# Expert tiles that start from earlier counts: ranked experts, weight splits between tiles, and a reordered last block

## The chip, the cores and the metric

The kernel runs on one core of a Trainium2 chip. The metric is device time in microseconds (us), of one execution; a version is judged by the median of several runs. A profiled execution has a time of its own, and all rows below come from one such execution.

## The reference

One pre-normalised layer over 8192 tokens (4 sequences of 2048) of width 512, in float32. The first half mixes the 16 heads of each token among themselves; the second sends each token through 2 of 8 experts.

```
x = x + attn(layernorm(x))          # Q, K, V = x @ W + b, heads of 32
                                    # scores over the 16 heads of one token, softmax, times V, then Wo and bo
h = layernorm(x)
gate = softmax(h @ Wg)              # 8 experts
top_w, top_idx = top 2 of gate, top_w normalised to sum 1
x = x + sum over the 2 chosen experts of top_w * (h @ We[expert])
```

Every product is needed in nearly full float32. The kernel gets it by splitting both factors into a high part (fp32r) and the rest, and adding three products (`PRODUCTS`).

## The kernel before

**The mixing stage.** The tokens are handled in 16 blocks of 512 (`NB`). In iteration b the engines project block b+1 to Q, K and V, attend block b in two halves (u = 0, 1), and route block b-1: layer norm, gate products (`logits`), top two (`choose`), a count of how many rows each expert has so far (`count_chosen` on PE, `find_places` on DVE) and eight indirect DMAs from POOL that write the normalised rows into a scratch tensor `xs` grouped by expert (`dispatch`). The running count of each expert is `base`. In the last iteration (b = 15, `final_iteration`) there is nothing left to project: block 15 is attended while block 14 is routed, and block 15 itself is routed later, between the first expert tiles.

**The expert stage.** `xs` is worked off in tiles of 128 rows of one expert, 135 tiles in all. For a tile, SP loads 260 KB of rows (`load_x`, a ring of 6 buffers), PE transposes them (`transpose`, issued two tiles ahead), ACT copies the high part and DVE subtracts the low part (`split`), PE multiplies with the expert's weights (12 products, L1558, into a ring of 3 PSUM banks), DVE scales by the gate weight (L1509, a ring of 4 output buffers) and POOL adds the rows into `out` with an indirect DMA (L1449). Which expert and which rows a tile has stands in tables that DVE computes from the counts (`make_tables`): part 0 for the first 36 tiles (`EARLY`), from counts that include block 14 but not 15, whole tiles only; part 1 for the other 99, from the full counts. All engines wait for part 0 by the semaphore `tb` before their first tile. An engine's work outside the tiles is placed by hand: `between(s, r)` runs after tile r of the s-th group of 12.

**Order around the change.** Each engine runs its own list in the order written. DVE's list at the end of `final_iteration` is `choose(14)`, `find_places(14)`, the last transposes, both bias adds, `make_tables(0)`, `lower_a(15, 1)`, then adds and three weight splits; PE cannot run `project_out(15, 1)` before `lower_a(15, 1)` and before `add(15, 0, tau)` frees the PSUM bank. SP waits for `tb` and for all of block 14's dispatches (`listed`) before its first tile load. The weights of an expert are loaded to `w_raw` (1 MB, SP), copied to the high part (`upper_expert`, ACT) and subtracted to the low part (`lower_expert`, DVE, L1008); PE's first three tiles wait for the split (`we_lo`). After the dispatches POOL writes four small marks, waits for them, and then adds tile after tile.

In short, in this order:

```
def final_iteration(b, r):            # DVE, end
    choose(r); lower_a(b, 0); find_places(r); transpose_weights(b, 1)
    transpose_v(b, 1); add_bias(b, 0); add_bias(b, 1); make_tables(0)
    lower_a(b, 1); add(b, 0, 0); add(b, 0, 1)
    lower_expert(0); lower_expert(1); add(b, 1, 0); lower_expert(2); add(b, 1, 1)
```

In the expert stage DVE then does `split` of tiles 0 to 2, `lower_expert(3)` to `(7)`, and tile 0.

## Time and profile before

| what | us |
|---|---|
| median of 3 runs | 1429.84 |
| lowest and highest of them | 1428.96, 1432.69 |
| the profiled execution's own time | 1427.78 |
| its span, first to last instruction | 1426.0 |
| PE busy | 1371.1 (96%) |
| DVE busy | 887.4 (62%) |
| ACT busy | 555.7 (39%) |
| POOL busy | 475.2 (33%) |

The span is 1.78 us shorter than the execution's own time: that much lies around the first and the last instruction. PE is the matmul engine, DVE the vector engine, ACT the scalar engine, POOL is GpSimd, and SP issues most DMAs. In a timeline row the first number is the start, the second how long the instruction or run of instructions took, and the bracket at the end is the engine's idle time before it and what released it.

### The profile page before, as it was taken

How to read it: one execution, taken by the hardware profiler on the slowest of the kernel's cores; microseconds unless marked ns; L12 is line 12 of the kernel's file. 1: busy time of each engine (PE TensorE's matmuls, PEld its weight loads, DVE VectorE, ACT ScalarE, POOL GpSimd, SP SyncE). 2: the span in 40 equal slices, each digit the busy share in tenths (PEclk: the TensorE clock that was granted, in tenths of full speed). 3: DMA queues.
4: the chain of work that ended last, by engine and by line, in shares of the span. 5: the costliest groups of instructions: out<-in, count | busy, mean ns of one | idle time of the engine just before them, and what ended most of it. 6: DMA issues, size and time to landing. Idle time of an engine off the chain costs nothing.

```text
span 1426.0 us, 31227 instructions
## 1 busy us (share of the span) xinstructions
PE 1371.1 (96%) x10480; PEld 1121.2 (79%) x10481; DVE 887.4 (62%) x2214; ACT 555.7 (39%) x967; POOL 475.2 (33%) x338
## 2 busy tenths in 40 slices
PE   6999999999999999999999999756999999999997
PEld 5888888888888888888888888645778888888886
DVE  5558666576586765856757657587655555555553
ACT  4446355364464553644545536343211111111111
POOL 2012232223322322233222232341365454544444
PEclk9999999999999999999999999977999999999999
DMA  6865767768678667576676675767799797888986
GB/s 230 220 164 169 234 195 211 211 189 266 202 209 254 187 208 207 173 239 201 189 227 163 222 206 145 241 223 187 149 242 204 154 175 157 172 168 158 172 167 98
DMA packets 207876, 277.57 MB, mean 195 GB/s; under 512 B 16272, under 2 KB 114960, under 8 KB 204944
## 3 DMA queue, kind: packets, MB, share of 16 engines
q1 hardware_dynamic: 177952, 206.52, 50.8%
q0 software_dynamic: 29808, 69.49, 22.7%
q8 instruction: 75, 1.23, 0.4%
q14 instruction: 41, 0.34, 0.1%
HBM read 133.01 MB, written 142.93 MB: 194 GB/s over the span
## 4 chain that ended last, share of the span: by engine, by line
PE 90%; issue 3%; DVE 3%; POOL 2%; DMA 1%; ACT 1%; POOLq 0%; SPq 0%; ACTq 0%
PE p_pr L1181 36%; PE p_ex_fo L1558 25%; PE p_gp L1230 11%; PE p_sc L1197 4%; PE p_ex_tp L1541 4%; PE p_pv L1215 4%; PE p_gp L1163 3%; PE p_gp L1248 2%; POOL xs_scratch L716 1%; PE p_sc L1266 1%; DVE s_w_lo L1008 1%; DMA s_ex_x<-xs_scratch 0%; DMA s_xin<-x 0%; DVE s_ex_xT L1495 0%; DMA xs_scratch<-s_xn,s_slot 0%
## 5 line engine op out<-in xcount | busy, mean ns | idle before, releaser
L1181 PE MATMUL p_pr<-s_xT,s_w_split 128*128 128x512 f32 x2304 | 548.2, 394 | 0.9 <-ACT s_outs L542 0.9
L1181 PEld LDWEIGHTS p_pr<-s_xT,s_w_split 128*128 128x128 f32 x2304 | 427.4, 188 | 94.7 <-issue 6.1
L1558 PE MATMUL p_ex_fo<-s_w_hi,s_ex_xT 128*128 x1080 | 372.2, 406 | 5.5 <-DVE s_ex_xT L1495 5.1
L1449 POOL DMA_INDIRECT out<-s_ex_y,s_row_of x135 | 208.4, 1543 | 241.8 <-issue 109.5
L1558 PEld LDWEIGHTS p_ex_fo<-s_w_hi,s_ex_xT 128*128 128x128 f32 x1080 | 204.6, 189 | 46.9 <-issue 6.5
L698 POOL TENSOR_TENSOR s_wts<-s_wts,s_total 128x1024 f32<-128x1024 f32 x32 | 75.6, 2363 | 426.9 <-DVE s_total L795 426.9
L1471 ACT CAST s_ex_xT<-p_ex_tp 128x512 fp32r<-128x512 f32 x135 | 79.1, 587 | 345.3 <-PE p_ex_tp L1541 345.3
L1558 PE MATMUL p_ex_fo<-s_w_lo,s_ex_xT 128*128 x540 | 212.4, 393 | 0.0
L716 POOL DMA_INDIRECT xs_scratch<-s_xn,s_slot x128 | 130.6, 1020 | 192.6 <-DVE s_slot L927 151.5
L1509 DVE TENSOR_SCALAR s_ex_y<-p_ex_fo,s_weight 128x512 f32<-128x512 f32 x135 | 101.3, 751 | 149.0 <-PE p_ex_fo L1558 136.1
L1230 PE MATMUL p_gp<-s_wo,s_a_split 128*128 128x512 f32 x768 | 183.5, 395 | 6.5 <-DVE s_x L826 5.7
L1230 PEld LDWEIGHTS p_gp<-s_wo,s_a_split 128*128 128x128 f32 x768 | 146.9, 192 | 37.7 <-DVE s_a_split L818 6.8
L826 DVE TENSOR_TENSOR s_x<-p_gp,s_x 128x512 f32<-128x512 f32 x64 | 43.6, 683 | 144.3 <-PE p_gp L1230 144.3
L1558 PEld LDWEIGHTS p_ex_fo<-s_w_lo,s_ex_xT 128*128 128x128 f32 x540 | 102.9, 191 | 17.8
L551 ACT ACTIVATE s_outs<-p_pr,s_bias 128x256 f32<-128x256 f32 x128 | 53.7, 471 | 156.3 <-PE p_pr L1181 156.3
L566 ACT COPY s_diag<-s_wtsT 32x1024 f32<-32x1024 f32 x95 | 99.4, 1047 | 9.9 <-DVE s_wtsT L804 8.9
L542 ACT ACTIVATE s_outs<-p_pr,s_bias 128x128 f32<-128x128 f32 x256 | 72.9, 369 | 71.5 <-PE p_pr L1181 71.5
L1495 DVE TENSOR_TENSOR s_ex_xT<-p_ex_tp,s_ex_xT 128x512 fp32r<-128x512 f32 x135 | 91.9, 681 | 0.0
L1541 PE MATMUL p_ex_tp<-s_ident,s_ex_x 128*128 128x128 f32 x540 | 82.1, 276 | 9.4 <-DMA s_ex_x<-xs_scratch 9.4
L1541 PEld LDWEIGHTS p_ex_tp<-s_ident,s_ex_x 128*128 128x128 f32 x540 | 67.7, 142 | 27.0 <-issue 10.6
L818 DVE TENSOR_TENSOR s_a_split<-p_pv,s_a_split 128x1024 fp32r<-128x1024 f32 x32 | 39.2, 1224 | 64.9 <-ACT s_a_split L574 64.9
L531 ACT CAST s_xT<-p_gp 128x512 fp32r<-128x512 f32 x64 | 36.0, 592 | 105.9 <-PE p_gp L1163 105.9
(154 smaller groups left out, 1404.0 us busy)
## 6 DMA issues: line engine op xcount, KB each, us to landing
s_ex_x<-xs_scratch SPq DMA_DIRECT2D x135, 260.0 KB, 3.2
s_xin<-x SPq DMA_DIRECT2D x16, 1024.0 KB, 6.5
q_scratch<-s_outs SPq DMA_DIRECT2D x64, 256.0 KB, 6.1
s_q<-q_scratch SPq DMA_DIRECT2D x64, 256.0 KB, 4.4
k_scratch<-s_outs SPq DMA_DIRECT2D x64, 256.0 KB, 4.4
s_kdi<-k_scratch SPq DMA_DIRECT2D x64, 256.0 KB
v_scratch<-s_outs SPq DMA_DIRECT2D x64, 256.0 KB, 3.1
s_v<-v_scratch SPq DMA_DIRECT2D x64, 256.0 KB, 4.7
```

The source lines that it names most:

```text
L542: ins = nc.scalar.activation(to[:, g, u], frm[:, g, u], ACT.Identity, bias=bias[:, o:o + 1])
L566: op = nc.scalar.copy(diag[on, :, c, :], wtsT[on])
L698: pool.tensor_tensor(wts[:, :, :, :], wts[:, :, :, :], total[:, :, :].unsqueeze(2).broadcast_to([P, PAIRS, H, NG]), ALU.mult).then_inc(wts ...
L716: pool.indirect_dma_start(xs, bass.IndirectOffsetOnAxis(slot[:, t, k:k + 1], 0), xn2[:, t, :], None).then_inc(listed, 16)
L1181: mm = pe.matmul(pr[:, o % 2, :], w_split[:, sp_, w, c, f:f + P], xT[:, mp, c, :], start=(n == 0), stop=(n == 3 * C - 1))
L1230: mm = pe.matmul(gp[:, tau, :], a_split[:, s_, c, 8 * tau:8 * tau + 8, :].rearrange("p h m -> p (h m)"), wo[:, m_, c, :], start=(k == 1), ...
L1449: pool.indirect_dma_start(out, bass.IndirectOffsetOnAxis(row_of[:, r:r + 1].bitcast(U32), 0), yout[:, r % Y_RING, :], None, compute_op=ALU ...
L1471: nc.scalar.copy(xT[:, r % PR_RING, 0], tp[:, r % PR_RING]).then_inc(xT_hi, 1)
L1495: dve.tensor_tensor(xT[:, r % PR_RING, 1], tp[:, r % PR_RING], xT[:, r % PR_RING, 0].bitcast(F32), ALU.subtract).then_inc(xT_lo, 1)
L1509: dve.tensor_scalar(yout[:, w, :], fo[:, r % PR_RING, :], weight[:, w:w + 1], None, ALU.mult).then_inc(y_done, 1)
L1541: mm = pe.transpose(tp[:, r % PR_RING, c, :], xin[:, r % X_RING, c * P:(c + 1) * P], ident[:, :])
L1558: mm = pe.matmul(fo[:, r % PR_RING, :], xT[:, r % PR_RING, s_, c, :], w.rearrange("p e m -> p (e m)"), start=(k == 0), stop=(k == 3 * C - 1))
```

## The change

1. **Ranking.** After block 12 is counted, DVE ranks the experts by count (`rank_experts`, 9 short steps at the end of iteration 13). Expert weights are then held by rank ("slot"), SP reads the expert's number from the ranking before each weight load, and tiles come in the order of the ranking.
2. **Tables from block 13.** Part 0 of the tables uses the counts up to block 13 (`count_early`), so the first 36 tiles need no row of blocks 14 and 15. The table code is split into four pieces; part 0 has 30 steps (21 before), part 1 has 24 (19 before), the pieces of part 1 run after tiles 18, 20, 22 and 24.
3. **Last block.** In `final_iteration` DVE runs the tables before `choose(14)`; `find_places(14)` moves behind the splits of tiles 0 and 1; the adds of half u = 1 come before those of u = 0. PE's `project_out(15, 1)` writes to the two score banks and no longer waits for `add(15, 0, tau)`; PE's `count_chosen(14)` follows it. Tile transposes use the two `pv` banks and one `pr` bank, tile products the two score banks and the other `pr` bank.
4. **Weights.** Slot 0 is split before the first tile, slot 1 after tile 3, slots 2 to 7 after tiles 8, 10, 26, 28, 30 and 32. SP loads slots 3 to 7 between tiles 0 and 8, and stores block 15's first-half result after tiles 3 and 5. All known tiles (0 to 47) wait for `we_lo`.
5. **Later places.** 36 tiles are written out ahead of the loop (24 before). Block 15's gate products move to tiles 7 to 11, `choose` to 14, its count to 16, its dispatches to tiles 16 to 23, the padding stores to 20 to 27.

```diff
-EARLY_UPPERS = 5
+LOWERED_BEHIND = (8, 10, 26, 28, 30, 32)
...
+        self.ex_tp = [bank.rearrange("p (c q) -> p c q", c=C) for bank in (*pv_banks, self.pr[:, 0, :])]
+        self.ex_fo = [*self.sc_banks, self.pr[:, 1, :]]
...
             if b == NB - 1:
                 load_x2(b)
                 sp.wait_ge(sc_ready, NB * NU)
                 sp.dma_start(mem.late[:, :], late).then_inc(late_in, 16)
-                for e in range(2, 6):
-                    load_expert(e)
-                store_x1(b, 0)
+                load_expert(2)
                 sp.wait_ge(pv_ready, NB * NU)
-                sp.wait_ge(listed, 16 * TPB * TOPK * (NB - 1))
+                sp.wait_ge(listed, 16 * TPB * TOPK * (NB - 2))
                 sp.wait_ge(tb, T_STEPS[0])
...
             dve.tensor_copy(diag[on, :, NC - 2, :], wtsT[on]).then_inc(diag_dve, 1)
-            transpose_v(b, 1)
-            add_bias(b, 0)
+            dve.wait_ge(v4_done, NB * NU)
+            count_early()
+            chain = count_tiles(0)
+            list_experts(0, chain)
+            list_ids(0, chain)
+            list_places(0, chain)
+            lower_a(b, 1)
             add_bias(b, 1)
-            dve.wait_ge(v4_done, NB * NU)
+            choose(r)
+            add(b, 1, 0)
+            lower_expert(0)
...
+        def add_last():
+            add(NB - 1, 1, 1)
+            find_places(NB - 2)
+            add_bias(NB - 1, 0)
+            add(NB - 1, 0, 0)
+            add(NB - 1, 0, 1)
...
                 times_v(b, 0)
-                count_chosen(r)
                 project_out(b, 0)
                 times_v(b, 1)
                 project_out(b, 1)
+                count_chosen(r)
...
+            if n < 2 * (NE - 3) and n % 2 == 0:
+                steps["load_expert"](3 + n // 2)
+            if n == 3:
+                steps["store_x1"](LAST, 1)
+            if n == 5:
+                steps["store_x1"](LAST, 0)
...
-        for r in range(PR_RING):
-            split(0, r)
-        for e in range(3, NE):
-            steps["lower_expert"](e)
+        split(0, 0)
+        split(0, 1)
+        steps["add_last"]()
+        split(0, 2)
         tiles(dve, tile, between)
```

**DVE, last iteration, from the transpose of the second half's weights (`s_wtsT`) on.** Before:

```order
L804 STREAM_TRANSPOSE s_wtsT<-s_wts 128x1024 [waits s1_diag_pool,s1_diag_act,s1_wts_done]
L1081 COPY s_diag<-s_wtsT 32x32x32 [waits s1_wtsT_done]
L812 STREAM_TRANSPOSE s_v<-s_v 128x1024 [waits s1_pv_ready]
L830 TENSOR_TENSOR s_x<-s_x,s_bo 128x1024 [waits s1_x2_in0]
L830 TENSOR_TENSOR s_x<-s_x,s_bo 128x1024 [waits s1_x2_in1]
L1086 MEMSET s_spare 128x520 [waits s1_v4_done]
L1089 CAST s_spare<-s_late_consts 128x1 [waits s1_late_in,s1_spare_set]
L944 MEMSET s_taken 128x9 [waits s1_late_in]
```

Now:

```order
L820 STREAM_TRANSPOSE s_wtsT<-s_wts 128x1024 [waits s1_diag_pool,s1_diag_act,s1_wts_done]
L1151 COPY s_diag<-s_wtsT 32x32x32 [waits s1_wtsT_done]
L979 SCALAR_TENSOR_TENSOR s_count<-s_base,s_consts 128x8 [waits s1_pl,s1_v4_done]
L995 MEMSET s_taken 128x9 [waits s1_late_in]
L996 TENSOR_SCALAR s_origin<-s_order_f 128x9
L997 TENSOR_TENSOR s_change<-s_order_f 128x8
```

The table chain (`s_count` on) follows the diagonal copy directly; the transpose of V stands earlier, the bias adds and the spare rows later.

**DVE, from the last table step's end to the second tile's split and what follows it.** `s_x<-p_sc,s_x` is `add(15, 1, tau)`, `s_w_lo` a weight split, `s_ex_xT` a tile's low part, `s_place` to `s_slot` are `find_places(14)`. Now:

```order
L844 TENSOR_TENSOR s_x<-p_sc,s_x 128x512 [waits s1_op_ready,s1_bo_done]
L1077 TENSOR_TENSOR s_w_lo<-s_w_raw,s_w_hi 128x2048 [waits s1_we_hi]
L1564 UNCONDITIONAL_BRANCH
L1568 SCALAR_TENSOR_TENSOR s_both<-s_ex_x,s_tile_ef 128x2 [waits s1_x_xT_hi]
L1572 COPY s_row_of<-s_ex_x 128x1
L1573 TENSOR_TENSOR s_ex_xT<-p_pv,s_ex_xT 128x512
L1578 TENSOR_TENSOR s_weight<-s_both 128x1 [waits s1_x_both_done]
L1568 SCALAR_TENSOR_TENSOR s_both<-s_ex_x,s_tile_ef 128x2 [waits s1_x_xT_hi]
L1572 COPY s_row_of<-s_ex_x 128x1
L1573 TENSOR_TENSOR s_ex_xT<-p_pv,s_ex_xT 128x512
L1578 TENSOR_TENSOR s_weight<-s_both 128x1 [waits s1_x_both_done]
L844 TENSOR_TENSOR s_x<-p_sc,s_x 128x512 [waits s1_op_ready,s1_bo_done]
```

The next row is the first of `find_places(14)`; before, all of that stood some 50 instructions earlier, ahead of the tables.

**SP, from the late constants on.** Before:

```order
L455 DMA s_late_consts<-late 128x264 [waits s1_sc_ready]
L423 DMA s_w_raw<-we 128x4x512 x4
L411 DMA out<-s_x 8x16x512 [waits s1_added]
L411 DMA out<-s_x 8x16x512
L1404 UNCONDITIONAL_BRANCH [waits s1_spare0_out,s1_tb,s1_cleared,s1_listed,s1_pv_ready]
```

Now, between the loads of the tiles (this piece stands after tile 0):

```order
L1483 TENSOR_LOAD s_tile_row [waits s1_x_both_done]
L1483 ISA x2
L1484 ISA
L1484 DMA s_ex_x<-xs_scratch 128x520
L438 TENSOR_LOAD s_order
L438 ISA x2
L439 ISA
L439 DMA s_w_raw<-we 128x4x512
L1483 TENSOR_LOAD s_tile_row [waits s1_x_both_done]
```

Four weight loads that stood ahead of the tiles are one now, and five stand among the tile loads, in the same queue.

## Rows read from the trace of the kernel before

**Rows 1.** Busy time, clock and DMA by stretch: us, then each engine, clock, DMA.
```profile
939.00:942.00 3.00, 3.00 (x15) 2.46 (x15) 2.94 (x4) 2.52 (x2) 1.10 (x2) 1.00 1.05 388
945.00:948.00 3.00, 0.00 (x0) 0.00 (x0) 2.72 (x12) 3.00 (x3) 0.91 (x1) 1.00 0.01 3
...
980.00:1000.00 20.00, 13.93 (x61) 9.92 (x60) 15.81 (x41) 4.07 (x8) 6.48 (x5) 0.83 0.58 116
...
1040.00:1060.00 20.00, 20.00 (x101) 16.52 (x100) 7.93 (x25) 3.52 (x6) 12.64 (x11) 1.00 1.02 290
...
1100.00:1200.00 100.00, 100.00 (x501) 82.64 (x501) 53.23 (x157) 18.78 (x32) 47.77 (x31) 1.00 0.85 166
```

**Rows 2.** Timeline of PE from the last attention block into the expert tiles.
```profile
935.44 7.16 PE L1230 MATMUL p_gp<-s_wo,s_a_split 128*128 128x512 f32 x24 [0.75 <-DVE s_a_split L818]
...
950.22 8.23 PE L1230 MATMUL p_gp<-s_wo,s_a_split 128*128 128x512 f32 x24 [5.73 <-DVE s_x L826]
...
970.69 0.79 PE L1558 MATMUL p_ex_fo<-s_w_hi,s_ex_xT 128*128 x1
...
984.83 0.50 PE L1558 MATMUL p_ex_fo<-s_w_hi,s_ex_xT 128*128 x1 [3.37 <-DVE s_ex_xT L1495]
...
991.18 1.61 PE L1248 MATMUL p_gp<-s_ident,s_xn 128*128 128x128 f32 x4 [2.13 <-DVE s_xn L860]
...
997.77 0.60 PE L1248 MATMUL p_gp<-s_ident,s_xn 128*128 128x128 f32 x4
998.30 0.43 PE L1266 MATMUL p_gp<-s_xT,s_wg 128*32 128x128 f32 x8
...
1035.69 0.50 PE L1558 MATMUL p_ex_fo<-s_w_hi,s_ex_xT 128*128 x1 [1.76 <-DVE s_ex_xT L1495]
```

**Rows 3.** The chain that ended last: two whole tiles, one after a stall.
```profile
993.48 4.46 PE p_ex_fo L1558 x12
...
1039.16 2.76 PE p_ex_fo L1558 x12
```

**Rows 4.** Timeline of DVE: table chain of part 0, weight splits, and block 15's choice.
```profile
936.21 1.25 DVE L804 STREAM_TRANSPOSE s_wtsT<-s_wts 128x1024 f32<-128x1024 f32 x1
...
942.42 0.15 DVE L945 SCALAR_TENSOR_TENSOR s_count<-s_base,s_consts 128x8 f32<-128x8 f32 x1
...
948.16 0.18 DVE L1003 CAST s_tile_expert<-s_tile_ef 128x36 uint32<-128x36 f32 x1
...
972.15 11.09 DVE L1008 TENSOR_TENSOR s_w_lo<-s_w_raw,s_w_hi 128x2048 fp32r<-128x2048 f32 x5
...
1016.03 0.18 DVE L878 TENSOR_REDUCE s_zsum<-s_ex 128x4 f32<-128x32 f32 x1
...
1018.66 0.19 DVE L910 TENSOR_TENSOR s_chosen<-s_choice 128x32 bf16<-128x32 f32 x1
```

**Rows 5.** Timeline of ACT: the high part of the last attended half.
```profile
944.55 1.01 ACT L574 CAST s_a_split<-p_pv 128x1024 fp32r<-128x1024 f32 x1 [3.01 <-PE p_pv L1215]
```

**Rows 6.** Timeline of POOL: dispatches of block 14 and the marks.
```profile
947.09 0.98 POOL L716 DMA_INDIRECT xs_scratch<-s_xn,s_slot  x1 [6.71 <-issue]
...
950.91 2.80 POOL L716 DMA_INDIRECT xs_scratch<-s_xn,s_slot  x1 [0.30 <-issue]
...
959.50 2.10 POOL L1459 DMA_DIRECT2D marks_scratch<-s_ident  x4
```

**Rows 7.** The page's group of dispatches: count, busy us, mean ns, idle.
```profile
L716 POOL DMA_INDIRECT xs_scratch<-s_xn,s_slot x128 | 130.6, 1020 | 192.6 <-DVE s_slot L927 151.5
```

**Rows 8.** DMA issues of the whole run: count, KB each, median us to landing.
```profile
s_ex_x<-xs_scratch SPq DMA_DIRECT2D x135, 260.0 KB, 3.2
...
s_w_raw<-we SPq DMA_DIRECT2D x8, 1024.0 KB, 9.8
out<-s_ex_y,s_row_of POOLq DMA_INDIRECT x135, 5.2
...
marks_scratch<-s_ident POOLq DMA_DIRECT2D x4, 0.0 KB, 1.9
```

More of the change, by code:

```diff
@@ L927, in find_places @@
             chain.step(dve.tensor_copy(slot[:, :, :], place_f[:, :, :]))
-        def make_tables(part):
-            lo, hi = ((0, EARLY), (EARLY, E_TILES))[part]
-            late = mem.late
-            index = LATE.of(late, "tile")[:, 0:hi - lo]
-            count, more, tiles, upto, end = mem.count, mem.more, mem.tiles, mem.upto, mem.end
-            taken, step = mem.taken, mem.step
-            past, e_of, start, first = (v[:, lo:hi] for v in (mem.past, mem.e_of, mem.start, mem.first))
+        square = lambda v: v.rearrange("p t k e -> p (t k) e")
@@ new lines, in count_early, with tables, count_tiles @@
+        def count_early():
+            dve.wait_ge(pl, (NB - 2) * P_STEPS)
+            dve.scalar_tensor_tensor(
+                mem.count[:, :], base[:, :], float(1 - P), CONSTS.of(cst, "first_row"), ALU.add, ALU.subtract).then_inc(tb, 1)
+        def tables(part):
+            lo, hi = ((0, EARLY), (EARLY, E_TILES))[part]
+            return lo, hi, LATE.of(mem.late, "tile")[:, 0:hi - lo], [v[:, lo:hi] for v in (mem.past, mem.e_of, mem.start, mem.first)]
+        def count_tiles(part):
+            lo, hi, index, (past, e_of, start, first) = tables(part)
+            tiles, end, taken, step, origin, change = mem.tiles, mem.end, mem.taken, mem.step, mem.origin, mem.change
+            upto, most = mem.upto, (EARLY, TOK // P)[part]
@@ L954, in make_tables @@
             chain.wait()
[L955 removed]
+            chain.step(dve.tensor_reduce(end[:, :], more, AX.X, ALU.add))
+            chain.step(dve.tensor_tensor(upto[:, :, :], by_expert(mem.rank[:, :]), by_slot(CONSTS.of(cst, "expert")), ALU.is_equal))
+            chain.wait()
+            chain.step(dve.tensor_tensor(upto[:, :, :], upto[:, :, :], by_expert(end[:, :]), ALU.mult))
+            chain.wait()
+            chain.step(dve.tensor_reduce(tiles[:, :], upto[:, :, :], AX.X, ALU.add))
@@ L970, in make_tables, with list_experts @@
             chain.wait()
+            return chain
+        def list_experts(part, chain):
+            lo, hi, index, (past, e_of, start, first) = tables(part)
+            shape = [P, hi - lo, NE]
+            chain.step(dve.tensor_tensor(
+                past, index.unsqueeze(2).broadcast_to(shape),
+                mem.end[:, :].unsqueeze(1).broadcast_to(shape), ALU.is_ge))
+            chain.wait()
+            chain.step(dve.tensor_reduce(e_of, past, AX.X, ALU.add))
+            chain.wait()
@@ new lines, in list_ids @@
+        def list_ids(part, chain):
+            lo, hi, index, (past, e_of, start, first) = tables(part)
+            shape, past2 = [P, hi - lo, NE], mem.past2[:, 0:hi - lo]
+            chain.step(dve.tensor_tensor(past2, past, mem.change[:, :].unsqueeze(1).broadcast_to(shape), ALU.mult))
+            chain.wait()
+            chain.step(dve.tensor_reduce(first, past2, AX.X, ALU.add))
+            chain.wait()
+            chain.step(dve.tensor_scalar(mem.tile_ef[:, lo:hi], first, mem.order_f[:, 0:1], None, ALU.add))
+            chain.wait()
```

287 lines of the change are left out of this document (159 added, 128 removed).

## The prediction

> **What bounds the kernel now.** The stretches come first: from 1100 to 1200 us PE is busy 100.00 of 100.00 us with 501 matmul records, 16 a tile (4 transposes and 12 products), so a tile costs 100 / (501 / 16) = 3.19 us and nothing but PE's own work sets the pace; DVE spends 53.23 us on the same tiles, 1.70 a tile, and so has 1.49 us to spare [rows 1]. The mixing stage is as full. What PE loses lies in between, and the timeline of PE shows where [rows 2]: the last two output products of block 15 start at 935.44 and 950.22 with 5.73 us of idling ahead of the second, the first expert product comes only at 970.69, and after it PE waits again, 3.37 us at 984.83 for a split that stands behind five weight splits (11.09 us in one piece [rows 4]), 2.13 us at 991.18 for block 15's norm, and 1.76 us at 1035.69, where the second table chain holds DVE. A tile that follows a stall also runs slowly: 4.46 us for 12 products against 2.76 [rows 3], in a stretch whose mean granted clock is 0.83, a mixture of 1.2 and 2.4 GHz [rows 1].
>
> So the gain on offer is the time from 935 to 1036 us that is not matrix work. I take it in two pieces: the start of tile 0, and the stalls from tile 0 to tile 15.
>
> **Start of tile 0.** Before, POOL must write block 14's rows before a tile can be read: its dispatches end at 959.50 [rows 6], then come the loads. Now the first 36 tiles read rows of blocks 0 to 13, which were written long before, and only the table has to be ready.
>
> - DVE: the transposes before it in the list wait for PE and POOL, whose work is unmoved. With 4.3 us of choice taken out ahead of it, the transpose at 936.21 [rows 4] is held by POOL's weights; with the transpose of V in front of it I put its end at 935.7 and the diagonal copy's at 936.3. The old chain took 948.16 + 0.18 - 942.42 = 5.9 us for 21 steps [rows 4]. The new one has 30 steps: two shrink, one pair over 288 elements and some seven short ones come in; I estimate 7.5 us, so 943.9.
> - PE: the first output product waits for `lower_a(15, 0)`, now without 33 choice steps ahead of it: 934.4 instead of 935.44, its end at 941.5 with the old 7.16 us. The old run needed 944.55 - (935.44 + 7.16) = 1.95 us from there to ACT's high part [rows 2, 5]; with it and its 1.01 us the high part is there at 944.6, after the tables. `lower_a(15, 1)` is done at 945.8. The tables are thus hidden by 0.7 us; uncovered they would cost their excess one for one.
> - The second output product starts at 945.8, and since PE has idled 2.4 us and not 5.73, I give it the speed of the full clock, 24 x 0.233 = 5.6 us (0.233 is 2.76 / 12 with the pipeline full), so 951.4. Both ends: 5.6, and the 8.23 of the old row.
> - SP sees the table at 943.9; five loads at 3.2 us each to landing [rows 8] are there by 951. Then three transposes, ACT, the split: first expert product at **954.0, so 16.7 us earlier** than 970.69. Slot 0's split (2.2 us, a fifth of 11.09) runs while PE multiplies.
>
> **Stalls from tile 0 to tile 15.** Before, they lie 1035.69 - 970.69 = 65.0 us apart. Fifteen tiles at 3.19 and block 15's four transposes (0.60) and gate products (0.43) [rows 2] make 52.3 with its count. **12.7 us** are stalls and slow clock, and their three causes go: the five splits are apart, the table chain is in four pieces, and DVE's spare 1.49 us a tile takes a 2.2 us split in two tiles; the transposes run two tiles ahead, so a late split does not reach PE. From tile 12 to 34 DVE gets some 25 us of extra pieces (four splits 8.9, tables about 11.4, scores, places and the choice, 1018.66 + 0.19 - 1016.03 = 2.8 [rows 4]) and has 22 x 1.49 = 33 us. Costed at nothing, as are the ranking (9 steps in iteration 13, where DVE waits for PE) and SP's eight reads of the ranking. ACT's copies lead the products by two tiles.
>
> **What is late next: POOL.** `find_places(14)` now comes after the splits of tiles 0 and 1, at about 956.5, and POOL has eight dispatches, four marks and a wait for them ahead of its first add. DVE may scale tile 4 only when tile 0's add has landed (ring of 4), the split of tile 7 stands behind that scale, and PE takes tile 7 at 954.0 + 7 x 3.19 + about 1.5 (tile 2 waits for its split) = 977.8.
>
> - Shortest: first dispatch 957.3; eight at 1.02 [rows 7] and 0.30 idle each, 967.9; marks 2.10 [rows 6], 970.0; landing 1.9 [rows 8], 971.9; first add about 972.2; landing 5.2 [rows 8], 977.4; scale 0.75 and split 1.0, 979.1. PE stalls **1.3 us**.
> - Longest: POOL once sat idle 6.71 us inside its dispatches, and went on at 947.09, when the DMA engines had just come down from 388 to 3 GB/s [rows 1, 6]; weight loads had filled them, and weight loads stand there again. Dispatches beside weight splits took up to 2.80 us [rows 6], 3.9 us more over the three that were touched. Marks and the add land later behind other traffic: I allow 5. Together **17 us**.
> - I take half of the 6.71 (one or two megabytes are in flight at that point, not four), 1 for DVE and 1 for landings: **6.5 us**.
>
> The Trainium skill, "SBUF — State Buffer", section "SBUF: two separate sides", has a rule against this: while DVE holds the port pair that it shares with GpSimd, "GPSIMD is locked out of the shared port pair and **cannot write the descriptors**". By it the bias add, the fill of the spare rows and slot 1's split, some 4 us of DVE, would stand in POOL's way where I count 1, and the forecast would be 3 us later; the 2.80 us row agrees with it.
>
> If DVE is late by a stall, block 15's norm behind tile 5 is late with it, and PE waits for it again at tile 7's extra transposes: 2 us, near the 2.13 of before [rows 2]. The idling costs clock: one tile at 4.46 instead of 2.76 [rows 3], 2 us with the transposes.
>
> **Sum.** -16.7 - 12.7 + 6.5 + 2 + 2 = -18.9 us from the profiled execution's 1427.78, so 1408.9. That execution lies 2.06 us under the median of the runs shown, 1429.84; with the difference kept, **1411 us** for a median.
>
> **Rivals.**
>
> - *POOL is in time.* Only the shortest chain holds: -29.4 + 1.3 from 1427.78 and 2.06 to the median, about 1402. For it: most dispatches run at the mean [rows 7]. Against: the 6.71 us. 0.22.
> - *POOL is held for nearly all of its longest chain.* 1420 to 1424, for it the weight loads issued beside its dispatches. 0.12.
> - *The DMA engines become the bound, and the kernel is slower.* Five weight loads (5.24 MB), block 15's stores (1.05) and tiles 6 to 15 (2.66) go through SP's one queue from about 953 on. With full tiles the engines moved 166 GB/s at a share of 0.85 [rows 1]; if that is a capacity, it is 195, and POOL's adds (0.26 MB in 3.19 us) take 82 of it. SP's queue keeps 113 GB/s, the 8.95 MB end at 1032, and tile 15, transposed ahead of tile 13's product, waits for them; that product came at about 1027 before. 5 us slower, 1435. It decides below some 115 GB/s for that queue; no gain at all from 121. Against it: 290 GB/s passed from 1040 to 1060 with PE busy all the time [rows 1], and 388 for weight loads. 0.07, and 0.05 for about no change between it and the others.
> - *The change does not start the tiles early.* Tile 2 still waits for block 14's places, since its bank holds the count. In my times they come at 956.5, 4 us before it; were that choice slow by as much again, it would cost only the excess. Within the range.
>
> **Numbers.** The forecast itself has 0.54, and with it and the two first rivals faster has 0.88. A measurement of this kernel can tell some 0.3%, 4.3 us. Range 1400 to 1421: from the case with POOL in time to the middle of the long hold; what is left out above is the rest of that, no change, and the DMA case.
>
> **What would show it.** Right: first expert product near 954; loads of tile 0 issued before block 14's dispatches; one stall of PE near tile 7, with DVE's scale of tile 4 waiting for an add's landing and POOL's first add near 977; none at tiles 3 and 15; the tile pace 3.19 after. Wrong: PE waiting for `s_ex_x` loads (DMA), for the table (`tb`) ahead of the first transposes, or at each weight split; POOL's first add before 973 with PE never idle.

## The result, and the profile after

The changed kernel takes 1423.16 us (median of 4 runs, 1421.10 to 1423.20), the kernel before beside it 1429.89 (4 runs). The ratio is 0.9948, 95% interval [0.9936, 0.9961]: faster by 6.7 us between the two medians, or 7.4 by the ratio, against 18.8 forecast (1429.84 - 1411). The profiled execution took 1423.18 us, with a span of 1421.4.

The timeline of PE shows how far the two pieces of the forecast came true.

```profile
932.86 8.27 PE L1308 MATMUL p_gp<-s_wo,s_a_split 128*128 128x512 f32 x24 [2.46 <-DVE s_a_split L834]
945.41 7.19 PE L1308 MATMUL p_sc<-s_wo,s_a_split 128*128 128x512 f32 x24 [2.39 <-DVE s_a_split L834]
...
955.18 0.50 PE L1651 MATMUL p_sc<-s_w_hi,s_ex_xT 128*128 x1 [1.01 <-DVE s_ex_xT L1573]
...
977.01 0.39 PE L1651 MATMUL p_sc<-s_w_hi,s_ex_xT 128*128 x1
977.24 0.60 PE L1630 MATMUL p_pv<-s_ident,s_ex_x 128*128 128x128 f32 x4
994.92 0.79 PE L1651 MATMUL p_sc<-s_w_hi,s_ex_xT 128*128 x1 [17.08 <-DVE s_ex_xT L1573]
...
999.99 0.60 PE L1326 MATMUL p_gp<-s_ident,s_xn 128*128 128x128 f32 x4
...
1026.90 0.48 PE L1651 MATMUL p_sc<-s_w_hi,s_ex_xT 128*128 x1
```

The second output product starts at 945.41 (945.8 forecast) and the first expert product at 955.18 (954.0 forecast, 970.69 before [rows 2]). Tiles 0 to 6 follow without a gap. Then PE waits 17.08 us for the split of tile 7, the one stall that is left; the product at 1026.90 is tile 15's, and there is none on the way to it. Why tile 7's split came late is read backwards from DVE and POOL. Three rows of DVE's timeline:

```profile
957.08 0.17 DVE L945 CAST s_slot<-s_place_f 128x8 uint32<-128x8 f32 x1
...
970.34 2.28 DVE L1077 TENSOR_TENSOR s_w_lo<-s_w_raw,s_w_hi 128x2048 fp32r<-128x2048 f32 x1
...
993.04 0.75 DVE L1587 TENSOR_SCALAR s_ex_y<-p_sc,s_weight 128x512 f32<-128x512 f32 x1 [20.41 <-issue]
```

DVE scales tile 4 only at 993.04, after 20.41 us of idling, since that output buffer is free when tile 0's add has landed. That landing has no record here; in e1, after the same idling of 20.43 us, it is recorded at 993.88, and DVE goes on at 993.96. And POOL's timeline, from block 14's dispatches to the first add and with its last:

```profile
958.03 1.24 POOL L732 DMA_INDIRECT xs_scratch<-s_xn,s_slot  x1 [22.45 <-DVE s_slot L945]
966.37 0.98 POOL L732 DMA_INDIRECT xs_scratch<-s_xn,s_slot  x1 [7.10 <-issue]
...
971.47 2.00 POOL L732 DMA_INDIRECT xs_scratch<-s_xn,s_slot  x1 [0.30 <-issue]
...
975.04 0.96 POOL L732 DMA_INDIRECT xs_scratch<-s_xn,s_slot  x1 [0.31 <-issue]
976.00 2.11 POOL L1538 DMA_DIRECT2D marks_scratch<-s_ident  x4
987.89 1.67 POOL L1529 DMA_INDIRECT out<-s_ex_y,s_row_of  x1 [9.78 <-issue]
...
1412.07 1.54 POOL L1529 DMA_INDIRECT out<-s_ex_y,s_row_of  x1 [1.21 <-DMA out<-s_ex_y,s_row_of]
```

The first add starts at 987.89, 11 to 16 us later than forecast (972 to 977). Two holes make it late: 7.10 us between the first and the second dispatch, in the very place where the kernel before had 6.71 [rows 6], and 9.78 us between the marks and the add. The DMA view of 955 to 1000 us names the second:

```profile
issues: line engine op xcount, KB each, median us to landing
s_w_raw<-we SPq DMA_DIRECT2D x5, 1024.0 KB, 9.0
s_ex_x<-xs_scratch SPq DMA_DIRECT2D x9, 260.0 KB, 6.1
...
out<-s_ex_y,s_row_of POOLq DMA_INDIRECT x6, 6.2
marks_scratch<-s_ident POOLq DMA_DIRECT2D x4, 0.0 KB, 7.8
```

A mark of 32 bytes lands after 7.8 us, 1.9 before [rows 8]. The last of the four was issued by 978.11 and landed at 986.03, so 7.92 us of this hole are its landing. The other 1.86 us pass in POOL's sequencer, which reads the first tile's entry in the tables only when the marks are there; in e3 below, which has no such wait in that place, it does so beside the dispatches. The stretches from tile 0 on, in the windows view, with busy time and count of each engine, PE's granted clock, and DMA share and rate:

```profile
core 0: us, PE busy (x) PEld busy (x) DVE busy (x) ACT busy (x) POOL busy (x), PEclk, DMA share, GB/s
955.00:977.00 22.00, 21.82 (x107) 18.05 (x108) 17.16 (x48) 6.72 (x9) 10.04 (x10) 1.00 0.88 296
978.00:994.00 16.00, 0.00 (x0) 0.00 (x0) 0.96 (x4) 0.46 (x1) 5.31 (x5) 0.64 0.73 187
995.00:1000.00 5.00, 5.00 (x13) 3.87 (x14) 4.71 (x15) 0.00 (x0) 3.27 (x3) 0.53 1.03 161
1100.00:1200.00 100.00, 100.00 (x504) 82.71 (x502) 52.88 (x156) 18.23 (x31) 47.80 (x31) 1.00 0.83 165
```

PE is full from tile 0 to 977, empty for 16 us, and comes back at a granted clock of 0.53, so at 1.2 GHz, the lower of its two levels, nearly throughout. From 1100 on the pace is the old one.

Set against the forecast, from one profiled execution to the other (-4.6 us in all, -18.9 forecast):

| term | forecast | measured | from |
|---|---|---|---|
| first expert product | -16.7 | -15.5 | 955.18 - 970.69 |
| tile 0 to tile 15 without the new stall, slow clock included | -12.7 + 2 | -10.4 | 1026.90 - 955.18 - 17.08 = 54.6, and 65.0 before |
| new stall at tile 7 | +6.5 | +17.1 | 17.08 |
| block 15's norm late | +2 | 0 | no wait at 999.99 |
| tile 15 to the end | 0 | +4.2 | the rest |

Of the last 4.2 us, 3.9 lie at the very end. From the start of the last add (1412.07) to the end of the span (1421.4) there are 9.3 us. The same two rows of the kernel before, POOL's last ones, give 1426.0 - 1420.63 = 5.4:

```profile
core 0 of [0], span 1426.0 us
start us, us, engine line op out<-in xcount [idle before <-releaser]
1418.26 1.54 POOL L1449 DMA_INDIRECT out<-s_ex_y,s_row_of  x1 [0.30 <-issue]
1420.63 1.54 POOL L1449 DMA_INDIRECT out<-s_ex_y,s_row_of  x1 [0.83 <-DMA out<-s_ex_y,s_row_of]
```

### The profile page after: what moved, and what is told of

Read it like the earlier page. It is cut to its first block, busy times and chain, and to the rows that moved or that the text cites. A ratio compares the mean times of both kernels' runs of the same rounds, so it can differ in the third digit from the quotient of the medians.

```text
span 1421.4 us, 31190 instructions
## 1 busy us (share of the span) xinstructions
PE 1366.9 (96%) x10480; PEld 1119.1 (79%) x10481; DVE 891.1 (63%) x2237; ACT 556.1 (39%) x967; POOL 478.3 (34%) x338
## 4 chain that ended last, share of the span: by engine, by line
PE 94%; issue 3%; DVE 1%; ACT 1%; POOL 1%; DMA 0%; POOLq 0%
PE p_pr L1258 36%; PE p_sc L1651 18%; PE p_gp L1308 12%; PE p_pr L1651 9%; PE p_sc L1274 4%; PE p_pv L1292 4%; PE p_pv L1630 3%; PE p_gp L1240 3%; PE p_gp L1326 2%; PE p_pr L1630 1%; PE p_sc L1344 1%; POOL xs_scratch L732 1%; PE p_sc L1308 1%; DMA s_xin<-x 0%; ACT s_diag L583 0%
## 5 line engine op out<-in xcount | busy, mean ns | idle before, releaser
L1651 PE MATMUL p_sc<-s_w_hi,s_ex_xT 128*128 x720 | 248.1, 406 | 18.1 <-DVE s_ex_xT L1573 18.1
L732 POOL DMA_INDIRECT xs_scratch<-s_xn,s_slot x128 | 129.0, 1008 | 215.1 <-DVE s_slot L945 173.9
L1308 PE MATMUL p_gp<-s_wo,s_a_split 128*128 128x512 f32 x744 | 176.3, 393 | 2.5 <-DVE s_a_split L834 2.5
L1651 PEld LDWEIGHTS p_sc<-s_w_hi,s_ex_xT 128*128 128x128 f32 x720 | 136.5, 190 | 45.5 <-issue 18.6
L1651 PE MATMUL p_sc<-s_w_lo,s_ex_xT 128*128 x360 | 141.5, 393 | 0.0
L1550 ACT CAST s_ex_xT<-p_pv 128x512 fp32r<-128x512 f32 x90 | 52.8, 588 | 220.6 <-PE p_pv L1630 220.6
L1587 DVE TENSOR_SCALAR s_ex_y<-p_sc,s_weight 128x512 f32<-128x512 f32 x90 | 67.5, 750 | 103.0 <-PE p_sc L1651 82.4
L1651 PE MATMUL p_pr<-s_w_hi,s_ex_xT 128*128 x360 | 123.2, 403 | 0.1
L1651 PEld LDWEIGHTS p_pr<-s_w_hi,s_ex_xT 128*128 128x128 f32 x360 | 67.7, 188 | 13.6 <-issue 0.4
L1651 PEld LDWEIGHTS p_sc<-s_w_lo,s_ex_xT 128*128 128x128 f32 x360 | 68.5, 190 | 11.8
L1274 PE MATMUL p_sc<-s_kdi,s_q 128*32 128x128 f32 x2048 | 70.9, 279 | 2.8 <-DVE s_wts L799 2.8
```

The source lines that it names most:

```text
L732: pool.indirect_dma_start(xs, bass.IndirectOffsetOnAxis(slot[:, t, k:k + 1], 0), xn2[:, t, :], None).then_inc(listed, 16)
L1274: mm = pe.matmul(sc[c * W:(c + 1) * W, t * NA:(t + 1) * NA, :], qst[:, :, :].rearrange("p h (g o) -> p o (h g)", g=NG)[:, token, :], kdi[: ...
L1308: mm = pe.matmul(mem.sc_banks[tau] if last else gp[:, tau, :], a_split[:, s_, c, 8 * tau:8 * tau + 8, :].rearrange("p h m -> p (h m)"), wo ...
L1587: dve.tensor_scalar(yout[:, w, :], fo[r % PR_RING], weight[:, w:w + 1], None, ALU.mult).then_inc(y_done, 1)
L1651: mm = pe.matmul(fo[r % PR_RING], xT[:, r % PR_RING, s_, c, :], w.rearrange("p e m -> p (e m)"), start=(k == 0), stop=(k == 3 * C - 1))
```

## The experiments

All times in us. "First product" is the start of tile 0's first expert product, "first add" that of POOL's first add. The stall is PE's before tile 7; "end" is from the start of the last add to the end of the span. The ratio is to the kernel before on the same chip, with its interval; without one the kernel was run once.

| kernel | time | ratio | first product | first add | stall | end |
|---|---|---|---|---|---|---|
| before | 1429.89 | | 970.69 | 984.77 | | 5.4 |
| changed | 1423.16 | 0.9948 [0.9936, 0.9961] | 955.18 | 987.89 | 17.08 | 9.3 |
| e1 idle instructions, changed | 1423.91 | 0.9958 [0.9941, 0.9975] | 956.08 | 988.95 | 17.13 | 9.4 |
| e2 idle instructions, before | 1429.66 | 1.0001 [0.9991, 1.0011] | 971.13 | 985.21 | | 5.4 |
| e3 marks first | 1411.24 | 0.9868 [0.9851, 0.9884] | 954.05 | 969.94 | 6.04 | 9.6 |
| e4 weight loads later | 1419.98 | 0.9933 [0.9916, 0.9950] | 952.47 | 982.60 | 14.21 | 9.5 |
| e5 12 small DMAs, changed | 1425.08 | 0.9970 [0.9958, 0.9983] | 960.52 | 987.01 | 12.76 | 9.5 |
| e6 12 small DMAs, before | 1424.69 | 0.9968 [0.9956, 0.9981] | 965.56 | 979.24 | | 5.3 |
| e7 3 small DMAs, changed | 1417.94 | | 952.65 | 980.20 | 14.38 | 9.5 |
| e8 marks early, loads later | 1417.22 | 0.9907 [0.9891, 0.9924] | 960.47 | 973.80 | 3.13 | 9.6 |
| e9 marks early, no wait behind them | 1410.31 | 0.9853 [0.9836, 0.9869] | 954.87 | 968.20 | 1.04 | 9.6 |
| e10 e9 with less traffic | 1405.15 | 0.9825 [0.9809, 0.9841] | 953.80 | 967.14 | 0 | 9.4 |
| e11 e3 with a closing wait | 1412.61 | 0.9879 [0.9863, 0.9896] | 953.84 | 969.67 | 6.25 | 10.3 |
| e12 four splits together | 1427.26 | 0.9975 [0.9965, 0.9986] | 954.30 | 987.63 | 17.73 | 9.4 |
| e13 e10, POOL's program shorter | 1407.49 | 0.9838 [0.9818, 0.9858] | 956.38 | 969.70 | 0 | 9.4 |
| e14 e10 without ranking | 1407.76 | 0.9848 [0.9825, 0.9872] | 955.45 | 968.79 | 0 | 9.5 |

### What the hole between the dispatches is

e1 and e2 put 16 idle instructions at the start of POOL's last mixing iteration (`b == NB - 1`), in the changed kernel and in the one before.

```diff
         def iteration(b, projects, routes, normalises):
+            if known(b) and b == NB - 1:
+                for _ in range(16):
+                    carry_wait(pool, carried)
             weights(b, 0)
```

> The changed kernel with 16 idle POOL instructions ahead of its first work in the last iteration; nothing else moves. Theory (code): the 7.10 us gap after the first of block 14's dispatches comes from where that place lies in POOL's instruction stream, since an 8 KB packet of the instruction queue falls into it. 16 instructions more put that place into POOL's idle time near 907 to 920 us: the gap falls to the usual 0.30, block 14's last dispatch starts at about 968 and not 975.04, the first add at about 981 and not 987.89, PE's stall at tile 7 falls from 17.08 to about 10 us, time about 1416. Rival (traffic, the reading of the prediction): the gap comes from weight loads that fill the DMA engines, or from the number of indirect DMAs so far; neither moves, the gap stays at 6 to 8 us and the time at 1423.

> The kernel before with the same 16 idle POOL instructions. Theory (code): the 6.71 us gap goes, the second dispatch starts near 940.7 and not 947.09, the last near 951 and not 957.48, and the first expert product, which waits for these rows, comes about 6 us earlier than 970.69: time about 1424. Rival (traffic): the gap stays, 1430.

The gap stayed in both: 7.32 us in e1, 6.78 in e2, and the times with it. The theory that it comes from a place in the program, which 16 instructions would have moved, fell.

In e3 the four marks come ahead of block 14's dispatches, and the gap was gone from between them (below). So e5, e6 and e7 put small DMAs of 32 bytes, to a scratch of their own, at the start of that iteration, near 907 us: 12 in the changed kernel and in the one before, 3 in the changed one.

```diff
+            if known(b) and b == NB - 1:
+                for i in range(12):
+                    pool.dma_start(small[i:i + 1, :], mem.ident[0:1, 0:NE]).then_inc(small_in, 16)
+                pool.wait_ge(small_in, 16 * 12)
             weights(b, 0)
```

> The changed kernel with 12 extra small POOL DMAs (32 bytes each, to a scratch of their own) and a wait for them at the start of POOL's last mixing iteration, near 907 us, where POOL idles for 13.7 us. The 16 idle instructions of the first experiment did not move the gap, and with four marks ahead of the dispatches it was gone from them, so the new theory (count) is that POOL pauses after a fixed amount of DMA work on its queue, at the 114th dispatch, until what it has issued has landed. Then the pause falls among the 12 small DMAs, block 14's dispatches run at 0.30 us gaps, the last starts near 967 and not 975.04, the first add near 981, PE's stall at tile 7 is about 10 us and the time about 1416. Rival (place): the pause belongs to block 14's dispatches themselves, in the company of other queues' traffic; the gap of 7 us stays and the time is 1423.

> The kernel before with the same 12 small DMAs near 907 us. Theory (count): the 6.71 us gap goes, the second dispatch starts near 940.7 and not 947.09, the last near 952, the first expert product some 5 us earlier than 970.69, time about 1424.5. Rival (place): gap and time as before, 1430.

> The changed kernel with 3 small DMAs in that place and not 12. It tells in what unit the amount is counted. If each DMA takes one entry per row and one for its end on each of the 16 engines (a dispatch of 128 rows 8 + 1, a small DMA 2), the 112 dispatches of blocks 0 to 13 take 1008, the 113th 1017, the 114th 1026; a limit of 1024 explains the pause ahead of the 114th, and ahead of the 113th with four marks (1016 + 9). With three (1014 + 9 = 1023) it must be back between the 113th and the 114th, 7 us, time 1423. If it counts packets as the trace has them (80 a dispatch, 32 a mark), three are enough to move it ahead of the 113th: no gap between the dispatches, time about 1416. If it counts DMAs, three move it into the dispatches of block 13 near 903 us: no gap either.

POOL's timeline of e5:

```profile
906.92 3.55 POOL L751 DMA_DIRECT2D small_scratch<-s_ident  x7
917.50 2.75 POOL L751 DMA_DIRECT2D small_scratch<-s_ident  x5 [7.03 <-issue]
925.54 1.93 POOL L714 TENSOR_TENSOR s_wts<-s_wts,s_total 128x1024 f32<-128x1024 f32 x1 [5.30 <-DMA small_scratch<-s_ident]
...
964.98 1.00 POOL L732 DMA_INDIRECT xs_scratch<-s_xn,s_slot  x1 [0.30 <-issue]
...
973.56 2.10 POOL L1545 DMA_DIRECT2D marks_scratch<-s_ident  x4
987.01 1.66 POOL L1536 DMA_INDIRECT out<-s_ex_y,s_row_of  x1 [11.34 <-issue]
```

The pause moved to between the 7th and the 8th small DMA, in e6 to the same place (5.36 us), and the dispatches ran at 0.30. In e7 it stayed between the first two dispatches, as expected, but it lasted 2.03 us where 7 were expected, and the time is 1417.94 where 1423 was. The count that was written down ahead of e7 holds: 8 + 1 entries on each of the 16 DMA engines for a DMA of 128 rows and 2 for a small one. 112 dispatches make 1008; a 113th (1017) goes through and a 114th (1026) waits; with 3 small ones the 113th ends at 1023 and goes through; 7 small ones (1022) go through and the 8th (1024) waits. So does the 8th of four marks and four small ones in e8 and e9. By this count POOL pauses when it would reach 1024. Counted in packets or in DMAs these places do not fit one number. By themselves the runs fix only that a dispatch weighs as much as 3.5 to 5 small DMAs: with 8 and 2 entries the places would fit as well, at a limit of 912. So it is shown that the place of the pause follows the amount of POOL's DMA work; the 1024 is an estimate that stands on the 9 and the 2. e7's one run, 1417.94, has the shorter pause in it: its first add comes 27.6 us after its first product, 32.7 in the changed kernel. The Trainium skill, "DMA: Bandwidth & Descriptors", section "The descriptor swizzle", gives 9 read and 9 write descriptors on each engine for a POOL-issued transfer of 1 MiB to 128 partitions; the 9 that fits here agrees with it.

Two more things stand in the traces. The count passes 2048 during the expert stage, near 1297 us in the changed kernel, and between 2020 and 2060 entries POOL's idle time before an add is 2.4 us at most in all sixteen kernels, so a pause of this size at the second 1024 is not seen. And in the six kernels that pause behind the first dispatch for 6.7 to 7.6 us (before, changed, e1, e2, e4, e12) POOL goes on 2.2 to 2.4 us after the last packet of that dispatch has ended, as if it waited for it; but in e7 it goes on before the first packet of its first dispatch, and among small DMAs 2.6 to 5.8 us after the last packet under way. What sets the length stays open.

What the pause is worth shows in e6 and not in e5. The kernel before gains 4.8 us net (1424.69, and 1429.50 without, on the same chip), although the wait behind the small DMAs starts POOL's multiply for block 15 at 923.75 and not at 920.41. In the changed kernel that delay is 5.3 us (925.54), all of it on the way to tile 0, and the stall shrinks by 4.3 only, since the marks, issued into the same traffic, now take 11.34 us before the first add and not 9.78. The expected 1416 did not come; the pause alone was not the price of the stall.

### What else holds the first add

e3 moves the marks and the wait for them ahead of the dispatches; e4 leaves the marks and moves SP's weight loads.

```diff
e3:
-            if routes:
+            if routes and not (known(b) and b == NB - 1):
                 dispatch(b - 1)
...
         for r in range(Y_RING):
             pool.wait_ge(added[r], 16)
+        steps["dispatch"](NB - 2)
e4:
+LOADED_BEHIND = (0, 12, 14, 16, 18)
...
-            if n < 2 * (NE - 3) and n % 2 == 0:
-                steps["load_expert"](3 + n // 2)
+            if n in LOADED_BEHIND:
+                steps["load_expert"](3 + LOADED_BEHIND.index(n))
```

> The changed kernel with POOL's four marks and the wait for them ahead of block 14's dispatches, in POOL's idle time before 958 us. Theory (the marks' landing and the code gap together hold the first add): the first add follows the last dispatch directly. With the code place moved out of the dispatches too it starts near 969, lands in 5 to 8 us, PE's stall at tile 7 is 0 to 3 us, time 1405 to 1409. With the gap still in the dispatches the first add starts near 976, stall 5 to 8 us, time 1411 to 1414. Rival (the adds themselves are the slow part behind the weight loads): the first add starts by 977 but lands 12 us or more later, stall over 10 us, time over 1416.

> The changed kernel with the weight loads of slots 4 to 7 issued behind tiles 12, 14, 16 and 18 and not 2, 4, 6 and 8. Theory (code gap, and marks that queue behind loads): the gap of 7.1 us stays; marks land in 2 to 3 us and not 7.8; first add near 983, adds land in about 5 us, stall about 11 us, time about 1417. Rival (the gap is weight traffic): gap falls below 3.5 us as well, first add near 979, stall about 6 us, time about 1412. Rival (marks don't queue behind loads): marks land in 7 us or more as now, time 1423.

POOL's timeline of e3:

```profile
935.28 2.13 POOL L1539 DMA_DIRECT2D marks_scratch<-s_ident  x4
959.68 1.07 POOL L732 DMA_INDIRECT xs_scratch<-s_xn,s_slot  x1 [22.28 <-issue]
961.06 0.99 POOL L732 DMA_INDIRECT xs_scratch<-s_xn,s_slot  x1 [0.30 <-issue]
...
968.68 0.96 POOL L732 DMA_INDIRECT xs_scratch<-s_xn,s_slot  x1 [0.30 <-DVE s_ex_y L1589]
969.94 3.05 POOL L1530 DMA_INDIRECT out<-s_ex_y,s_row_of  x1 [0.30 <-issue]
```

The first add follows the last dispatch at once, 18 us earlier than in the changed kernel, and the stall falls to 6.04, where 0 to 3 was expected; so the time, 1411.24, is 2 us above that case's range (1405 to 1409). Stall and time lie in the ranges of the other case, a pause still among the dispatches, but for another reason: the dispatches run at 0.30, and what is left is the add's landing, 10.8 us. Of the pause 2.8 us are to be seen: the places are ready at 956.12 and the first dispatch starts 3.56 us later, 0.78 in the changed kernel. In e4 the gap stayed (6.95), the marks took 6.7 us (expected: 2 to 3) instead of 7.8, the hole behind them was 7.21 us instead of 9.78, and the stall fell by 2.9, 3 us less than expected: weight loads are only part of what the marks wait behind. What else moves in that time are block 14's own dispatches, eight times 260 KB ahead of the marks in POOL's queue, and block 15's stores. The trace of e4 points to the dispatches: 141 GB/s were moved from 973.3 to 980.4 us, half of the changed kernel's 283 (976 to 986), the dispatches' last packet ended at 979.58, and the two marks whose landing is recorded landed at 980.22 and 980.39.

The profiled executions of e4 and e7 also start tile 0 2.7 and 2.5 us earlier than the changed kernel's. Their two output products ran shorter, 7.09 and 5.73 us in e4 and 7.37 and 5.74 in e7 against 8.27 and 7.19, and neither edit stands there; so this part of their lower times is not shown to be an effect of the edits.

e8, e9 and e10 put the marks near 907 us, with 8 or 4 small DMAs behind them, so that the pause falls there. e8 waits for them at once and moves the weight loads; e9 waits only ahead of the dispatches and leaves SP alone; e10 is e9 with the weight loads behind tiles 12 to 18 and block 15's first-half stores behind tiles 13 and 15.

```diff
e9:
+            if known(b) and b == NB - 1:
+                for r in range(Y_RING):
+                    pool.dma_start(mem.marks[r:r + 1, :], mem.ident[0:1, 0:NE]).then_inc(ring[r], 16)
+                for i in range(4):
+                    pool.dma_start(small[i:i + 1, :], mem.ident[0:1, 0:NE]).then_inc(small_in, 16)
             weights(b, 0)
...
             put(b, 1)
+            if known(b) and b == NB - 1:
+                for r in range(Y_RING):
+                    pool.wait_ge(ring[r], 16)
+                pool.wait_ge(small_in, 16 * 4)
...
e10 too (with e4's edit):
-            if n == 3:
+            if n == 13:
                 steps["store_x1"](LAST, 1)
-            if n == 5:
+            if n == 15:
                 steps["store_x1"](LAST, 0)
```

> The changed kernel with the four marks and 8 small DMAs near 907 us (so neither marks nor pause lie behind block 14's dispatches) and the weight loads of slots 4 to 7 behind tiles 12 to 18. Theory (the first add was late by pause, marks and traffic, and by nothing else): dispatches from 956.9 to 967, first add near 967, landing in 5 to 6 us, tile 4 scaled by 975, no stall or under 1 us at tile 7, time 1401 to 1406. Rival (something else holds tile 7, as block 15's norm behind tile 5): stall of 3 to 6 us at tile 7 or at the norm, time 1408 to 1412.

> The changed kernel with its four marks and 4 small DMAs issued near 907 us, and the wait for them only ahead of block 14's dispatches, so that POOL's work for block 15's attention is not held as it was when the wait stood directly behind them (its multiply at 920 us started 5 to 6 us late there). The pause falls behind the 7th of the 8. Theory: first expert product near 954.5, dispatches from 956 to 967 without a pause, first add near 967 and so 3 us earlier than with the marks directly ahead of the dispatches (969.94), PE's stall at tile 7 near 3 us and not 6.04, time 1407 to 1409. Rival (the first add's landing, 10 us, is set by the rows that POOL's dispatches have put into the same queue, whenever it is issued): stall 5 to 6 us, time 1410 to 1412.

> The same, with the weight loads of slots 4 to 7 behind tiles 12 to 18 and block 15's first-half stores behind tiles 13 and 15, so that SP's queue moves only tile rows and slot 3's weights beside the dispatches. Theory (SP's traffic makes the adds land late): first add near 967 lands in 6 us, no stall over 1 us at tile 7, time 1402 to 1405. Rival (POOL's own dispatches, 2.1 MB ahead of the add in its queue, make it late): it lands in 8 us or more, stall 1 to 4 us, time 1405 to 1409.

e8 had the stall down to 3.13 us but missed its time by 11: the wait behind the small DMAs held POOL's multiply until 926.84, and the first product came at 960.47. That was my placing, and e9 mends it: 954.87. There the first add starts at 968.20 and lands in 8.4 us, PE waits 1.04 us for the scale and then 3.22 for block 15's norm, the wait that the prediction had put behind the stall:

```profile
978.57 0.50 PE L1661 MATMUL p_sc<-s_w_hi,s_ex_xT 128*128 x1 [1.04 <-DVE s_ex_xT L1583]
984.81 1.78 PE L1340 MATMUL p_gp<-s_ident,s_xn 128*128 128x128 f32 x4 [3.22 <-DVE s_xn L892]
```

e9's time, 1410.31, is above the 1407 to 1409 that its theory gave and inside its rival's 1410 to 1412: the add came 1.7 us earlier than in e3 and not 3, the wait at tile 7 fell further than expected, and the norm's wait, which the expectation did not have, came on top.

In e10, with SP's queue down to tile rows and one weight load, the add lands in 5.9 us, PE waits 0.31 and 0.17 us at block 15's norm and not for tile 7, and the time is 1405.15, ratio 0.9825 [0.9809, 0.9841], the best of all kernels here. That is the upper edge of the expected 1402 to 1405. SP's traffic made the adds late, as the theory said; the rival (POOL's own dispatches do) would have had 8 us.

### The split of weights, the ranking, and the end

e12 puts the splits of slots 4 to 7 in one piece behind tile 32.

```diff
-            if n in LOWERED_BEHIND:
+            if n in LOWERED_BEHIND[:2]:
                 steps["lower_expert"](2 + LOWERED_BEHIND.index(n))
+            if n == LOWERED_BEHIND[-1]:
+                for e in range(4, NE):
+                    steps["lower_expert"](e)
```

> The changed kernel with the weight splits of slots 4 to 7 in one piece behind tile 32 and not behind tiles 26, 28, 30 and 32. Theory (a split alone hides in DVE's spare time of two tiles, several in one piece don't): 9.1 us of DVE in one piece against some 6.4 us of lead, PE stalls 3 to 5 us at tile 35 and runs the next tile slowly (2 us), time 1427 to 1430. Rival (DVE's spare time hides it anyway): no stall over 0.5 us, 1423.

```profile
1096.68 0.49 PE L1654 MATMUL p_sc<-s_w_hi,s_ex_xT 128*128 x1 [2.51 <-DVE s_ex_xT L1573]
```

PE waits 2.51 us at tile 36, and the time is 4.1 us above the changed kernel's. So these splits have to stand apart, as the prediction had it; the stall is half a microsecond under the expected 3 to 5, and with the slow tile behind it the time is as expected.

e11 makes POOL wait for the landing of three adds ahead of the third-last one, as it does at a change of expert. e13 writes out 24 tiles of POOL's and not 36. e14 replaces the count in the ranking's key by 0, so that slot and expert are the same.

```diff
e11:
+            if isinstance(s, int) and s == STEPS and r == 0:
+                for d in range(1, Y_RING):
+                    pool.wait_ge(
+                        added[(r - d) % Y_RING], s * (16 * BODY // Y_RING) + 16 * ((r - d) // Y_RING) + 32)
e13:
...
-        tiles(pool, tile, between)
+        tiles(pool, tile, between, 2 * BODY)
e14:
-            chain.step(dve.scalar_tensor_tensor(key[:, :], key[:, :], float(NE), expert, ALU.mult, ALU.subtract))
+            chain.step(dve.scalar_tensor_tensor(key[:, :], key[:, :], 0.0, expert, ALU.mult, ALU.subtract))
```

> The changed kernel with the marks ahead of the dispatches (1411.2) and one thing more: before the third-last add POOL waits until the three adds before it have landed, as it does at a change of expert. From the start of the last add to the end of the span there were 5.4 us in the kernel before, which had such a change there, and 9.3 to 9.6 in every version of the changed one, which has none. Theory (the closing of POOL takes longer with more of its adds not yet waited for): 5.5 us, time about 1407. Rival (it comes from something else in the changed program): 9.5 us as before, time about 1411.

> The version of the last-but-two run (marks early, less traffic, 1405.2) with POOL's tiles written out up to 24, as in the kernel before, and not up to 36; POOL's work and its order stay, its program is shorter by 12 tiles. Theory (the 4 us longer closing, from the last add to the end of the span, belongs to POOL's longer program): 5.4 us from the start of the last add to the end and not 9.5, time about 1401. Rival (it belongs to something else): 9.5 us, time 1405.

> The same version without the ranking: the key counts nothing, so slot and expert are the same number, as in the kernel before, and the tiles come in the experts' order. It prices the ranking by itself, and tells whether the closing depends on which tiles come last. Theory (ranking costs and brings nothing in time here, since its steps lie where DVE waits and every slot's weights are split in time in either order): 1405, and with it 9.5 us of closing. Rival (the closing is set by the tiles that come last): 5.4 us from the last add to the end, time about 1401. Rival (an order by experts brings weights too late): a stall of PE at a change of expert, time over 1408.

None of the three brought the end back to 5.4 us: 10.3, 9.4 and 9.5. Every version of the changed kernel has the 4 us, none of the kernel before, and changing the place of POOL's code (e1), the amount of DMA (e5), the last waits (e11), the length of POOL's program (e13) or the order of the tiles (e14) left them there. The records narrow it down: the last add lands after much the same time in both kernels (at 1416.58, 4.5 us after its start; 4.8 us in the kernel before), and what differs comes after it. POOL's closing drain, an instruction that the views leave out, ends 4.6 us after that landing, and the span ends 4.8 us after it; in the kernel before the span ends 0.5 us after it. The 4.8 are the same in every variant of the changed kernel whose last landing is recorded, the 0.5 in e2 and e6. What the drain waits for stays open. e14 also prices the ranking: 0.9848 [0.9825, 0.9872] against e10's 0.9825 [0.9809, 0.9841]. The intervals overlap, so neither a cost nor a gain of the ranking is shown.

## Why the prediction was wrong, by its own steps

**What bounds the kernel** was read rightly: the gain lay between 935 and 1036 us, the tables are hidden (DVE waits 1.33 us for ACT behind them), and the pace after is the old one.

**Tile 0**: 15.5 us and not 16.7. The missing 1.2 us are the second output product: 7.19 us long where I took 5.6 between ends of 5.6 and 8.23, of which 0.4 came back by its earlier start.

**The stalls from tile 0 to tile 15** went as forecast, -10.4 with the slow clock against -10.7, and no split of weights reached PE.

Of the 14.3 us between the forecast and the profiled execution (-18.9 and -4.6), 10.6 are the new stall, 4.2 the end, 1.2 tile 0 and 0.3 the other stalls; the norm gave 2 back.

**The step that failed is the new POOL term**, "I take half of the 6.71 (one or two megabytes are in flight at that point, not four), 1 for DVE and 1 for landings: 6.5 us". The mechanism was right (first add late, DVE's scale of tile 4 late, PE waits at tile 7), its size was 17.08, the longest chain that I had worked out. Its three parts measured: the pause 7.10 where about 3.5 was allowed (half of 6.71); DVE's share 1.04 (one dispatch of 2.00 beside slot 1's split), as allowed; the wait for the marks 9.78 (7.92 to the landing, 1.86 in POOL's sequencer) where about 2.2 and a share of 1 us stood. The reason for halving was a misreading: the row of 6.71 us ended when the weight loads ended, so I tied it to them. Two rows of one trace can end together by chance; here the pause belongs to the amount of DMA work on POOL's queue, came back wherever that amount was reached, and kept 6.95 us in e4, where four of the five weight loads had been moved away. And 1.9 us for a mark's landing was read from a stretch with 89 GB/s (959 to 962 us of the kernel before), and used in one with 283 (976 to 986).

**Block 15's norm** (2 us) cost nothing, since the stall ahead of it covered it; it came back as 3.22 in e9, when the stall had gone. **The slow clock** cost about what was forecast, 2.5 us where 2 stood: tile 7's 12 products took 5.23 us (994.92 to the end of the row at 999.75, 0.40 long), 2.76 at full speed. **The end** had no term at all, and 4.2 us lie there.

**The rivals.** "POOL is held for nearly all of its longest chain", 0.12, is what happened, at 1423 inside its 1420 to 1424. That its 17 us equal the measured 17.08 is in part luck: of its parts, DVE's share of 3.9 was 1.04, and where 5 stood for later landings the wait for the marks alone took 7.6 more than the shortest chain had. And without the 4.2 us at the end, which no chain had, the time would have been 1419, below that range. POOL was not in time; the DMA engines did not become the bound for tile rows, as PE never waited for one; the tiles did start early. The rule that I had set against the change, of the Trainium skill, "SBUF — State Buffer", section "SBUF: two separate sides", holds for weight splits: a POOL instruction that begins beside one takes longer, 2.00 us here, 3.06 in e1 and 3.05 in e3 where 0.96 or 1.6 is usual. Beside the bias add a dispatch took 1.24. So 1 to 2 us and not 3, and e9 has the same DVE work (bias add, adds and fill, from 956.84 to 959.93) beside dispatches at 0.30 us gaps: the rule is not what made the pause.

## What to carry to other kernels

When a change brings transfers forward, cost the small DMAs that someone waits for in the traffic they will meet, and behind what their own queue still has to move, not in the stretch where they stood: a few bytes behind megabytes took 7.8 us and not 1.9, and 6.7 when the other queue's loads had been thinned out. A hole in an engine's row that no wait explains should be moved on purpose (other code ahead of it, other DMAs ahead of it) before it is given a cause. And where one buffer's return gates everything, bring its first return forward first: moving four marks of 32 bytes (and with them the pause) was worth 12 us, more than the change itself had brought.

## What the runs showed of the hardware

- POOL stopped, for 2 to 7.6 us, once, after a fixed amount of DMA work since the start of the program, in both kernels and in all fourteen experiments. Counted as 9 entries for an indirect DMA of 128 rows and 2 for a small one, the amount is 1024; no such stop was seen where the count passes 2048. In the kernel before it stood on the path to tile 0, and moving it away gained 4.8 us net.
- A 32-byte DMA of POOL landed in 1.9 us beside 89 GB/s, in 7.8 beside 283 GB/s, and in 6.7 beside 141 GB/s, there directly after the last packet of POOL's own dispatches.
- The granted clock fell while PE idled for 17 us, and the next 5 us ran at 0.53: 12 products in 5.23 us, 2.76 at full clock.
- From the last add to the end of the program there were 5.3 to 5.4 us in one kernel and its variants and 9.3 to 10.3 in the other. The difference lies between the last add's landing and the end of POOL's closing drain, 0.5 against 4.8 us from that landing to the end of the span, and five experiments did not find its cause.
